# A graph network's update between two edge passes: gate, normalisations and negative part on other engines

## The edit

The gate, `g * skip + (1 - g) * agg`, was a scaled copy of agg on ScalarE and an instruction with multiplication and addition per tile on VectorE. It becomes two scaled copies on ScalarE and one addition for four tiles on VectorE. Both normalisations go from ScalarE to VectorE, the second without its Relu, which is now applied in ScalarE's turned copy. The minimum with zero times alpha goes from GpSimd to VectorE.

```diff
@@ -1031,8 +1031,6 @@
                         pt(y, y, over(gamma), ALU.mult).then_inc(s_gamma, 1)
                         pool.wait_ge(s_gamma, q + 1)
                         pt(y, y, over(beta), ALU.add).then_inc(s_beta, 1)
-                        pool.wait_ge(s_beta, q + 1)
-                        nc.gpsimd.tensor_scalar(quad(SUM, q), quad(skip, q), 0.0, alpha, ALU.min, ALU.mult).then_inc(s_low, 1)
 
                     def onto_x(q):
                         if q % CQ == 0:
@@ -1062,7 +1060,7 @@
 
                     def sums_to_rows(q):
                         if q >= 2:
-                            pe.wait_ge(s_part, (q - 1) * GT)
+                            pe.wait_ge(s_part, (q - 1) * 2 * GT)
                         for j, t in enumerate(four(q)):
                             last = nc.tensor.transpose(tile(ps_A[q % 2], j), tile(SUM, t), ident[:, :])
                         last.then_inc(s_A, 1)
@@ -1117,22 +1115,14 @@
                     def agg_part(q):
                         act.wait_ge(s_A, q + 1)
                         act.wait_ge(s_gate, q // CQ + 1)
+                        act.wait_ge(s_skip[q // CQ], 16)
                         for j, t in enumerate(four(q)):
                             nc.scalar.activation(tile(SUM, t), tile(ps_A[q % 2], j), ACT.Copy, scale=other[:, t:t + 1]).then_inc(s_part, 1)
-
-                    def normal(q):
-                        act.wait_ge(s_aff[0], q // CQ + 1)
-                        for t in four(q):
-                            nc.scalar.activation(tile(skip, t), tile(skip, t), ACT.Identity, bias=shift[0][:, t:t + 1], scale=scale[0][:, t:t + 1]).then_inc(s_norm, 1)
-
-                    def hidden(q):
-                        act.wait_ge(s_aff[1], q // CQ + 1)
-                        for t in four(q):
-                            nc.scalar.activation(tile(SUM, t), x_tile(t), ACT.Relu, bias=shift[1][:, t:t + 1], scale=scale[1][:, t:t + 1]).then_inc(s_h, 1)
+                            nc.scalar.activation(tile(skip, t), tile(skip, t), ACT.Copy, scale=gate[:, t:t + 1]).then_inc(s_part, 1)
 
                     def hidden_T(q):
                         act.wait_ge(s_T, q + 1)
-                        nc.scalar.copy(quad(skip, q), ps_T).then_inc(s_hT, 1)
+                        nc.scalar.activation(quad(skip, q), ps_T, ACT.Relu).then_inc(s_hT, 1)
 
                     def source_rows(q):
                         act.wait_ge(s_mm, q + 1)
@@ -1153,10 +1143,6 @@
                             hidden_T(tick - TO_OUT)
                         if live(tick):
                             agg_part(tick)
-                        if live(tick - TO_NORM):
-                            normal(tick - TO_NORM)
-                        if live(tick - TO_HIDDEN):
-                            hidden(tick - TO_HIDDEN)
                         if live(tick - TO_OUT):
                             source_rows(tick - TO_OUT)
 
@@ -1182,12 +1168,21 @@
                         v.tensor_tensor(other[:, ts], z[:, ts], gate[:, ts], ALU.mult).then_inc(s_gate, 1)
 
                     def gated(q):
-                        dve.wait_ge(s_part, (q + 1) * GT)
+                        dve.wait_ge(s_part, (q + 1) * 2 * GT)
+                        v.tensor_tensor(quad(skip, q), quad(skip, q), quad(SUM, q), ALU.add).then_inc(s_rst, 1)
+                        dve.wait_ge(s_rst, q + 1)
                         for t in four(q):
-                            v.scalar_tensor_tensor(tile(skip, t), tile(skip, t), gate[:, t:t + 1], tile(SUM, t), ALU.mult, ALU.add).then_inc(s_rst, 1)
+                            v.bn_stats(stats[0][:, t * 6:t * 6 + 6], tile(skip, t)).then_inc(s_stat1, 1)
+
+                    def normal(q):
                         for t in four(q):
-                            dve.wait_ge(s_rst, t + 1)
-                            v.bn_stats(stats[0][:, t * 6:t * 6 + 6], tile(skip, t)).then_inc(s_stat1, 1)
+                            last = v.tensor_scalar(tile(skip, t), tile(skip, t), scale[0][:, t:t + 1], shift[0][:, t:t + 1], ALU.mult, ALU.add)
+                            last.then_inc(s_norm, 1)
+
+                    def hidden(q):
+                        for t in four(q):
+                            last = v.tensor_scalar(tile(SUM, t), x_tile(t), scale[1][:, t:t + 1], shift[1][:, t:t + 1], ALU.mult, ALU.add)
+                            last.then_inc(s_h, 1)
 
                     def spread(k, c):
                         ts = tiles(c)
@@ -1200,8 +1195,11 @@
                         dve.wait_ge(s_std[k], c + 1)
                         link(v.reciprocal(scale[k][:, ts], var[k][:, ts]))
                         v.scalar_tensor_tensor(shift[k][:, ts], mean[k][:, ts], -1.0, scale[k][:, ts], ALU.mult, ALU.mult).then_inc(s_aff[k], 1)
+                        dve.wait_ge(s_aff[k], c + 1)
 
                     def prelu(q):
+                        dve.wait_ge(s_beta, q + 1)
+                        v.tensor_scalar(quad(SUM, q), quad(skip, q), 0.0, alpha, ALU.min, ALU.mult).then_inc(s_low, 1)
                         dve.wait_ge(s_low, q + 1)
                         v.scalar_tensor_tensor(quad(skip, q), quad(skip, q), 0.0, quad(SUM, q), ALU.max, ALU.add).then_inc(s_prelu, 1)
 
@@ -1251,10 +1249,14 @@
                             affine(1, c - 2)
                         if live(tick + AHEAD):
                             dots(tick + AHEAD)
+                        if live(tick - TO_NORM):
+                            normal(tick - TO_NORM)
                         if live(tick - TO_PRELU):
                             prelu(tick - TO_PRELU)
                         if live(tick - TO_STATS):
                             x_stats(tick - TO_STATS)
+                        if live(tick - TO_HIDDEN):
+                            hidden(tick - TO_HIDDEN)
                         if live(tick - TO_OUT):
                             target_rows(tick - TO_OUT)
                             if (tick - TO_OUT) % CQ == CQ - 1:
```

## The computation

```python
g = sigmoid(concatenate([skip, agg, skip - agg], axis=-1) @ Wg + bg)
rst = g * skip + (1.0 - g) * agg
mu, var = rst.mean(-1, keepdims=True), rst.var(-1, keepdims=True)
rst = (rst - mu) * lax.rsqrt(var + 1e-05) * gamma + beta
rst = where(rst >= 0, rst, alpha * rst)
x = x + rst
h = maximum(_layernorm(x, axis=-1), 0.0)
h_src = h @ W_src.T          # and h_dst = h @ W_dst.T
```

## The kernel as it stood

| what | value |
|---|---|
| median of three runs | 4857.62 us |
| the profiled execution, its own time | 4852.36 us |
| its span in the profile | 4850.6 us |
| busy: PE, PEld, DVE, ACT, POOL | 69%, 62%, 66%, 40%, 69% |
| one q on GpSimd outside the minimum: L1026, L1031, L1033, L1041, mean | 1277, 1205, 1212, 1269 ns |
| one q on ScalarE: turned copy L1135, copy of the products L1141, mean | 582, 595 ns |
| one q on VectorE: reduction L1169, addition from PSUM L1216, mean | 674, 674 ns |
| four bn_stats on VectorE (L1190, L1211), in the timeline | 0.86 us |
| four transposes of the second normalisation (L1075), in the timeline | 0.66 to 1.06 us |
| between 2420 and 2620 us: busy of DVE, ACT, POOL in 20 us, from and to | 12.8 to 18.4, 7.8 to 14.5, 12.5 to 19.5 us |

### One profiled run, no edit

The page is one execution under the profiler, slowest core; times in us unless marked ns, Lnnn a source line. Parts: engine busy times, 40 slices in busy tenths (PEclk is TensorE's granted clock), DMA queues, the critical chain, the costliest instruction groups (busy, mean ns, idle before and its releaser), DMA issues. The chain is left out here.

```text
span 4850.6 us, 100144 instructions
## 1 busy us (share of the span) xinstructions
PE 3360.9 (69%) x23649; PEld 3019.1 (62%) x23983; DVE 3220.9 (66%) x9189; ACT 1933.5 (40%) x4265; POOL 3341.3 (69%) x3462
## 2 busy tenths in 40 slices
PE   0856666666666666666544888888888888888886
PEld 0345655565565655555544677777777777777775
DVE  5546666666666666666585477777777777777776
ACT  0523333333333333333355444444444444444443
POOL 0077777777777777777385777777777777777771
PEclk9968788887888788888667799999999999999997
DMA  5666555555656555565514555555555555555554
GB/s 127 216 174 169 168 169 168 167 168 168 169 167 168 167 168 168 168 168 167 137 32 88 134 120 118 121 119 119 119 118 119 118 119 120 118 119 119 119 119 120
DMA packets 896517, 681.32 MB, mean 140 GB/s; under 512 B 437917, under 2 KB 740114, under 8 KB 896147
## 3 DMA queue, kind: packets, MB, share of 16 engines
q1 hardware_dynamic: 763339, 349.88, 28.1%
q0 software_dynamic: 133120, 330.78, 26.3%
HBM read 628.32 MB, written 51.80 MB: 140 GB/s over the span
## 5 line engine op out<-in xcount | busy, mean ns | idle before, releaser
L528 POOL DMA_INDIRECT ARENA<-qv_table,ARENA x1664 | 1577.1, 948 | 745.6 <-issue 486.4
L528 POOL DMA_INDIRECT ARENA<-hs_table,ARENA x1664 | 1586.3, 953 | 551.3 <-issue 485.0
L612 PE MATMUL banks<-ARENA 128*128 128x128 f32 x9984 | 1526.2, 311 | 478.7 <-ACT SUM L673 373.4
L612 PEld LDWEIGHTS banks<-ARENA 128*128 128x128 f32 x9984 | 1386.6, 220 | 555.7 <-issue 554.5
L769 DVE TENSOR_TENSOR ARENA<-ARENA,banks 128x512 f32<-128x512 f32 (+1 forms) x832 | 784.6, 943 | 3.1 <-issue 1.1
L645 ACT ACTIVATE ARENA<-banks 128x512 f32<-128x512 f32 (+1 forms) x832 | 498.8, 600 | 663.6 <-remote 305.2
L738 DVE TENSOR_TENSOR ARENA<-ARENA,banks 128x512 f32<-128x512 f32 x416 | 285.7, 687 | 713.5 <-DMA ARENA<-qv_table,ARENA 619.7
L673 ACT COPY SUM<-banks 128x512 f32 x416 | 244.0, 587 | 1044.1 <-DVE ARENA L782 1040.6
L565 PE MATMUL banks<-ARENA 128*128 128x132 f32 x3328 | 644.7, 327 | 0.0
L558 PE MATMUL banks<-ARENA 128*128 128x128 f32 x3328 | 569.5, 328 | 103.6 <-ACT ARENA L645 73.4
L558 PEld LDWEIGHTS banks<-ARENA 128*128 128x128 f32 x3328 | 574.3, 245 | 56.1 <-issue 23.0
(11 more groups left out here) (174 smaller groups left out, 3448.6 us busy)
## 6 DMA issues: line engine op xcount, KB each, us to landing
ARENA<-ks_table SPq DMA_DIRECT2D x1664, 64.0 KB
ARENA<-in_xe_T SPq DMA_DIRECT2D x416, 256.0 KB
ARENA<-qv_table,ARENA POOLq DMA_INDIRECT x1664
ARENA<-flag_table SPq DMA_DIRECT2D x416, 64.0 KB
ARENA<-hs_table,ARENA POOLq DMA_INDIRECT x1664
ARENA<-ed_table SPq DMA_DIRECT2D x1664, 3.0 KB
qv_table<-ARENA SPq DMA_DIRECT2D x100, 128.0 KB
ks_table<-ARENA SPq DMA_DIRECT2D x100, 128.0 KB
```

The source lines that it names most:

```text
L528: pool.indirect_dma_start(out=ring[k][:, j * width:j * width + row], out_offset=None, in_=table, in_offset=bass.IndirectOffsetOnAxis(ap=in ...
L612: last = nc.tensor.matmul(at, tile(msg[r % 2], j * S + s), tile(onehot[r % 2], j), start=j == 0, stop=j == GT - 1, skip_group_check=True)
```

## A guess before measuring

No engine was full; a loop from VectorE's second normalisation through TensorE and ScalarE back to VectorE was to set the tick. On 4857.6 us, +36 us in ten live ticks and +9 us in others, +45 in all, gave 4903 us, range 4862 to 4945.

## On the chip

Run time went up by 1.3%.

The kernel after takes 4921.93 us (median of four runs, 4919.63 to 4924.3) against 4859.47 us before: 62.5 us slower, a ratio of 1.0127 with a 95% interval of 1.011 to 1.0145. The span of its profiled execution is 4922.5 us, 71.9 us more than before. That is more than the medians say, because the profiled execution of before was 7.1 us faster than its median and that of after 2.4 us slower.

What follows compares the result with a forecast made beforehand.

Steps and rivals of the forecast that it cites:

- No engine is full, and the tick is set by waits: Ticks 15 to 25, all stages live, 8.4 us each: no engine full; after the change a tick becomes a loop of waits.
- GpSimd came nearest to full before: Live ticks of the kernel before: GpSimd is the engine nearest to full, with about 7 us of work for four tiles.
- The loop of 10.5 to 11 us per tick without stalls: Per live tick: transposes 0.9, turned copy 0.6, copies 2.8, about 6 to 7 us on VectorE up to the second normalisation.
- The path named, through the transposes: ScalarE's turned copy waits through TensorE for the second normalisation on VectorE; VectorE's next addition waits for ScalarE's copies behind it.
- The copies were put at 2.8 us: ScalarE's scaled copies ahead of VectorE's addition: 1.14 + 1.65 = 2.8 us per tick instead of 1.14 us.
- Stalls of 1 to 2 us per tick beside GpSimd: VectorE's instructions without PSUM operands stall while GpSimd works, adding 1 to 2 us to each live tick.
- GpSimd's product with gamma against the minimum: On GpSimd this product starts as VectorE's first normalisation ends, right ahead of VectorE's minimum; part of the 1 to 2 us.
- 12 us per tick, +36 us in ten ticks: Ticks 15 to 25: loop plus stalls come to 12 us per tick, +3.6 us in each of ten ticks.
- +9 us in ticks 5 to 14 and 25 to 32, from more stalls on VectorE: In these ticks GpSimd has shorter work but VectorE more stalls: +9 us.
- The rival, in which losing the minimum frees GpSimd and makes the kernel 26 us faster: GpSimd sets the pace, four normalisations take 0.6 us: 25 times 2.1 us, less half, gives 4831 us; faster by over 0.2%: 0.13.
- the sign as forecast: Whole kernel: slower by over 0.2%, chance 0.77; within 0.2%, chance 0.10.

## Afterwards

### Why the prediction was right, and which of its terms were too small

The main cause of the 62.5 us is a loop across engines that work in order. The second normalisation stood near the end of VectorE's tick; TensorE's transposes waited for it, ScalarE's turned copy for them, ScalarE's scaled copies stood behind that copy, and VectorE's next addition waited for those. In five of the ten ticks in which all stages are live (15 to 25) it was so, with 3.71 us of wait in each; in the other five ScalarE waited instead for statistics that VectorE computed behind the normalisation, and the wait was 2.4 to 3.6 us. With the same instructions and only this normalisation issued at the head of VectorE's tick, the kernel took 4885.5 us, 30.2 us above before instead of 62.5, and the ten live ticks 100.9 us instead of 130.05. The second cause is VectorE's work: with the loop broken it was busy for 90.3 of those 100.9 us, against 70.9 us before. Stalls, the time by which instructions of VectorE take longer beside GpSimd, are a part of it: with GpSimd's three operations behind the normalisation cut to one column of 128, the ten ticks took 111.6 us, and with both edits 86.45 us, against 83.59 before. But the kernel before had 11.0 us of such stalls in its ten ticks, against 19.8 after, so 8.8 us of stalls are new.

**No engine is full, and the tick is set by waits.** Right for the outcome: after the change GpSimd is busy for 42.7 of 130 us, ScalarE for 37.8 and VectorE for 94.8, and still the tick is 13.0 us. The reading that GpSimd came nearest to full before was wrong: in the same ten ticks it was busy for 61.3 of 83.6 us, and VectorE for 70.9. So the change gave its work to the busiest engine.

**The loop of 10.5 to 11 us per tick without stalls.** Right in size: with most of GpSimd's work taken away the tick was 11.2 us. The path named, through the transposes, released ScalarE in five of the ten ticks; the ring through ScalarE's square roots wasn't named, and that the mean over both kinds of tick came out near the sum is luck. The parts were off in both directions as well. The copies were put at 2.8 us, the sum of two groups measured alone; in one row they follow each other at 0.54 us a pair, 2.3 us in all. The transposes took 1.1 us and not 0.9: TensorE's granted clock was 0.58 on average over the ten ticks, against 0.75 before, so more of the time at its lower level of 1.2 GHz, and four transposes took 1.11 us where the faster ones of before took 0.66.

**Stalls of 1 to 2 us per tick beside GpSimd.** This is at the upper end: the max-and-add took 1.46 instead of 0.69 us, and four tiles of the second normalisation 2.35 instead of 1.1 us, 2.0 us per tick together. Named ahead was GpSimd's product with gamma against the minimum. But the minimum, at 0.48 us, got in ahead of it; the product stalled the max-and-add behind the minimum, and GpSimd's addition onto x and its next product stalled the second normalisation, which costs more as it stands in the loop. The Trainium skill, in "SBUF — State Buffer", section "Who interferes with whom", says that a VectorE instruction with two SBUF inputs contends with a GpSimd instruction that reads SBUF, that tensor_scalar can contend too, and that the later one to issue blocks fully. The trace agrees: the max-and-add, with two inputs, took 1.46 us beside GpSimd's product with gamma and 0.69 us when that product was cut to one column; no one of 40 normalisations of a tile took more than 1298 ns where the median took 334; and bn_stats, outside that rule, took 0.86 us per four beside GpSimd as without it, so not every instruction without PSUM operands stalls, as the prediction had it. Waiting until that product ended, 0.92 us, and then its own 0.69 us would make 1.61 us for the max-and-add, 0.15 us more than it took.

**12 us per tick, +36 us in ten ticks.** The mis-sized term: 13.0 us and +46.5 us. Half of the miss is the stalls, at 2.0 us instead of the 1.5 in the middle of their range; half is the loop, at 11.0 us (13.0 - 2.0), where 12 us leaves room for 10.5 only.

**+9 us in ticks 5 to 14 and 25 to 32, from more stalls on VectorE.** The second mis-sized term, by half, and its reason missed: they measured 12.1 and 6.1 us, 18.2 in all, and in ticks 5 to 15 the gate, the max-and-add and the normalisation were stretched by about 9 us in all before and after alike. What grew there is VectorE's busy time, from 58.3 to 66.1 us, and its wait for ScalarE's scaled copies, from 6.5 to 12.2 us, while its wait for GpSimd's product fell from 9.0 to 6.9 us. The second normalisation hardly runs in these ticks: with it at the head of the tick they took 86.5 us and with it on ScalarE 86.1, against 86.9 after, and with it alone moved 75.7, near the 74.8 of before. With the gate alone put back they took 87.7 us. What is left is the first normalisation and the minimum, now on VectorE, which no run took back.

Cutting GpSimd's work gave back 16.2 us there, but the kernel before wasn't run with that cut, so this doesn't make GpSimd the cause. GpSimd does stand in these ticks' path in both kernels: before, it went through a tick of 7.20 us without a gap; after, a tick of 7.48 us is a ring in which GpSimd waits 1.82 us for VectorE's first normalisation, and VectorE 1.47 us for GpSimd's product.

**The rival, in which losing the minimum frees GpSimd and makes the kernel 26 us faster.** GpSimd did lose 52 us of work, and it turned into waiting: its product with gamma then waited for 145.7 us for the first normalisation, against 38.4 us before. The normalisations were not short either: four tiles took 1.11 us undisturbed, where the rival had 0.6. A relief on an engine that wasn't the limit was worth nothing.

The total of 4921.9 us lies 19 us above the 4903 forecast, within the range of 4862 to 4945, with the sign as forecast and, in the live ticks, the mechanism in its main part. How much the move of one part costs was misjudged once more in a later expectation: with the second normalisation alone moved to VectorE, the ten ticks took 98.9 us where 105 to 112 were expected. It closes the loop but makes only 15.3 of 46.5 us, as the loop still held short work. Putting back the gate alone gave 8.2 us in the ten ticks. The price of the first normalisation and of the minimum on VectorE wasn't measured, neither apart nor together, and no run moved ScalarE's square roots to another place in the tick.

### What to carry to other kernels

When work moves to another engine in a software pipeline, write down for every wait in a tick what stands in front of the awaited instruction on its own engine; where the chain comes back to the engine on which it began within one tick, the sum around it is the tick, however idle the engines are. Look at every kind of tick, as a square root at the head of some of them can close another ring. Then the order within the tick can be worth nearly as much as the choice of engine (29.1 us here, against 34.9 for taking the normalisation off VectorE): what another engine waits for goes to the head of the tick, ahead of the engine's own waits. And work taken from GpSimd is no gain unless GpSimd ends something, while VectorE's instructions of the kinds that stalled here (two SBUF inputs, or tensor_scalar) should be counted with waiting for GpSimd where the two meet. Before a stall is called the price of a change, count the stalls of the kernel before.

### What the runs showed of the hardware that was not expected

- A row of short instructions can wait more than once: four normalisations of a tile on VectorE, 1.1 us undisturbed, took 3.02 us beside two GpSimd instructions of 1.25 and 1.26 us. As none took more than 1298 ns, at least two of the four waited. GpSimd was also stretched: its addition of beta took 1.42 us where it began while VectorE's max-and-add still ran, and 1.09 us in the kernel before at 2564.40 us, where it was VectorE's gate instructions that stood still beside it.
- The minimum times alpha on 128x512 took 478 ns on VectorE and 2090 ns on GpSimd, less than the 692 ns of VectorE's addition or max-and-add of the same size.
- ScalarE's alternating copies from PSUM and from SBUF started 0.25 and 0.29 us apart, though each row shows 0.36 to 0.41 us; neighbouring rows overlap, and the sum of their durations overstates the row.
